# Attention scores as half-height matmuls, issued four at a time into shared PSUM banks

## The edit

The scores of two heads that share 128 rows are no longer made with zeros in the other head's rows. Each score is a matmul on 64 rows of `q_st` and `k_st`, at row 0 or row 64 of the array. `q_st` is half as wide, its zeros and their memsets go. Four scores are issued together every fourth slot, right behind `pv`, which moves one slot later. Three score banks and two transpose banks become five shared banks: each group of four scores takes four, rotating by one from group to group; the transposes use the fifth and, once its maximum is done, the group's first. The maxima of a group run in its slots 0, 0, 1 and 2. `T` has eight buffers. In the final step's tail the same banks are reused under the new names. The core of the diff:

```diff
@@ -38,10 +38,12 @@
 GROUPS = C * G
 HP = AH // 2
 PRE = 3
-RING = 4
+RING = 8
 LAG = 3
-PV = HG + LAG
-OUT = AH + LAG
+QUADS = UNITS // HG
+MAX_AT = (0, 0, 1, 2)
+PV = HG + LAG + 1
+OUT = AH + LAG + 1
 EVAC_DVE = (1, 5, 7, 11, 15)
 NT = 8
 PD = 32
@@ -226,7 +228,7 @@
 WHEN = schedule()
 
 M_BANKS = 2
-S_BANKS = 3
+A_BANKS = HG + 1
 M_TILES = {}
 for _slot in WHEN["pe"]:
     for _s, _b in _slot:
@@ -315,7 +317,7 @@
         ams = [sb(f"am_{i}", [P, C, S]) for i in range(2)]
 
 
-        q_st = sb("q_st", [P, 2, AH, P], F32R)
+        q_st = sb("q_st", [P, 2, HP, P], F32R)
         k_st = sb("k_st", [P, HP, S], F32R)
         T = sb("T", [P, RING, S])
         nmx = sb("nmx", [P, RING])
...
@@ -359,7 +360,7 @@
-            k_in0=16 * 8, k_in1=16 * 8, k_in2=16 * 8, k_in3=16 * 8, q_in0=16 * 16, q_in1=16 * 16, score=UNITS, row_max=UNITS, probs=UNITS, turned=UNITS, evac_act=C * (AH - len(EVAC_DVE)), evac_dve=C * len(EVAC_DVE),
+            k_in0=16 * 8, k_in1=16 * 8, k_in2=16 * 8, k_in3=16 * 8, q_in0=16 * 16, q_in1=16 * 16, score=QUADS, row_max=UNITS, probs=UNITS, turned=UNITS, evac_act=C * (AH - len(EVAC_DVE)), evac_dve=C * len(EVAC_DVE),
@@ -432,6 +433,18 @@
         def unit(u):
             return u // AH, u % AH
 
+        def score_bank(a, u):
+            n, i = divmod(a * UNITS + u, HG)
+            return pb[(n + i) % A_BANKS]
+
+        def turn_bank(a, u):
+            n, i = divmod(a * UNITS + u + LAG, HG)
+            return pb[(n if i % 2 else n + HG) % A_BANKS]
+
+        def product_bank(i):
+
+            return score_bank(LAST, UNITS - 1) if i % 2 else turn_bank(LAST, UNITS - 5)
+
         def evac_by(u):
             return "evac_dve" if u % AH in EVAC_DVE else "evac_act"
 
@@ -477,7 +490,7 @@
                     for r, hl in enumerate((0, 0, 1, 1)):
                         src = q_d[b, c, hl].rearrange("(n h d) s -> h d n s", h=2, d=AD)
                         for h in range(2):
-                            sp.dma_start(q_st[(4 * h + r) * AD:(4 * h + r + 1) * AD, c % 2, :, :].rearrange("p (n h) i -> p h n i", h=2)[:, h, :, :].bitcast(F32), src[h]).then_inc(sems[f"q_in{c % 2}"], 16)
+                            sp.dma_start(q_st[(4 * h + r) * AD:(4 * h + r + 1) * AD, c % 2, :, :].bitcast(F32), src[h]).then_inc(sems[f"q_in{c % 2}"], 16)
 
                 load_x(0)
                 for (dst, src), loaded in sp_loads:
...
@@ -734,23 +747,32 @@
                             ins = mm(bank(stg, b)[:, 0:E], OnT[:, kt, :], wo[:, kt, :], kt == 0, kt == KE - 1)
                         ins.then_inc(full(stg, b), 1)
 
-                def score(a, u):
-                    qt, h = unit(u)
-                    if h == 0:
+                def score(a, n):
+
+                    qt, g = divmod(n, G)
+                    if g == 0:
                         pe.wait_ge(sems[f"q_in{qt % 2}"], at(f"q_in{qt % 2}", a, 16 * 8 * (qt // 2 + 1)))
-                    if qt == 0 and h % HG == 0:
-                        pe.wait_ge(sems[f"k_in{h // HG}"], at(f"k_in{h // HG}", a, 16 * 8))
-                    pe.wait_ge(sems["row_max"], at("row_max", a, u + 1 - S_BANKS))
-                    if a == 0 and u == 0:
-                        pe.wait_ge(setup["zeros"], 4)
-                    mm(ps[(a * UNITS + u) % S_BANKS][:, :], q_st[:, qt % 2, h, :], k_st[:, h // 2, :], True, True).then_inc(sems["score"], 1)
+                    if qt == 0:
+                        pe.wait_ge(sems[f"k_in{g}"], at(f"k_in{g}", a, 16 * 8))
+                    pe.wait_ge(sems["row_max"], at("row_max", a, HG * n))
+                    last = HG * n - LAG - 2
+                    pe.wait_ge(sems[evac_by(last)], at(evac_by(last), a, evac_at(last)))
+                    for j in range(HG):
+                        rows, pair = slice(P // 2 * (j % 2), P // 2 * (j % 2 + 1)), (HG * g + j) // 2
+                        ins = pe.matmul(score_bank(a, HG * n + j)[:, :], q_st[rows, qt % 2, pair, :], k_st[rows, pair, :], start=True, stop=True, tile_position=(P // 2 * (j % 2), 0))
+                    ins.then_inc(sems["score"], 1)
 
                 def turn(a, u):
 
                     pe.wait_ge(sems["probs"], at("probs", a, u + 1))
-                    pe.wait_ge(sems[evac_by(u - 2)], at(evac_by(u - 2), a, evac_at(u - 2)))
+                    n, i = divmod(u + LAG, HG)
+                    if i == 1:
+                        pe.wait_ge(sems["row_max"], min(at("row_max", a, HG * n + 1), B * UNITS))
+                    else:
+                        was = u - 1 if i == 0 else u - 2
+                        pe.wait_ge(sems[evac_by(was)], at(evac_by(was), a, evac_at(was)))
                     for kt in range(C):
-                        ins = pe.transpose(pt[u % 2][:, kt * P:(kt + 1) * P], T[:, u % RING, kt * P:(kt + 1) * P], ident[:, :])
+                        ins = pe.transpose(turn_bank(a, u)[:, kt * P:(kt + 1) * P], T[:, u % RING, kt * P:(kt + 1) * P], ident[:, :])
                     ins.then_inc(sems["turned"], 1)
 
                 def pv(a, n):
...
@@ -809,16 +832,14 @@
 
                 for s_ in range(SLOTS):
                     a, u = divmod(s_ - LEAD, UNITS)
-                    if 0 <= a < B and u % 2 == 0:
-                        score(a, u)
-                    b, v = divmod(s_ - LEAD - LAG, UNITS)
-                    if 0 <= b < B:
-                        turn(b, v)
-                    if 0 <= a < B and u % 2 == 0:
-                        score(a, u + 1)
-                    a, v = divmod(s_ - LEAD - PV, UNITS)
-                    if 0 <= a < B and v % HG == 0:
-                        pv(a, v // HG)
+                    b, v = divmod(s_ - LEAD - PV, UNITS)
+                    if 0 <= b < B and v % HG == 0:
+                        pv(b, v // HG)
+                    if 0 <= a < B and u % HG == 0:
+                        score(a, u // HG)
+                    a, v = divmod(s_ - LEAD - LAG, UNITS)
+                    if 0 <= a < B:
+                        turn(a, v)
                     a, v = divmod(s_ - LEAD - OUT - 1, UNITS)
                     if 0 <= a < B and v % AH == 0:
                         turn_out(a, v // AH)
...
@@ -1405,16 +1423,16 @@
                     if u == 0:
                         dve.wait_ge(sems["score_bias"], at("score_bias", a, 16))
                     dve.wait_ge(sems["turned"], at("turned", a, u + 1 - RING))
-                    dve.wait_ge(sems["score"], at("score", a, u + 1))
-
-
-                    dve.tensor_tensor_reduce(T[:, u % RING, :], ps[(a * UNITS + u) % S_BANKS][:, :], ams[a % 2][:, qt, :], -1.0, 3e38, ALU.add, ALU.min, nmx[:, u % RING:u % RING + 1]).then_inc(sems["row_max"], 1)
+                    dve.wait_ge(sems["score"], at("score", a, u // HG + 1))
+
+
+                    dve.tensor_tensor_reduce(T[:, u % RING, :], score_bank(a, u)[:, :], ams[a % 2][:, qt, :], -1.0, 3e38, ALU.add, ALU.min, nmx[:, u % RING:u % RING + 1]).then_inc(sems["row_max"], 1)
 
                 def evac(a, v):
                     n = v // HG
                     dve.wait_ge(sems["turned"], at("turned", a, v + 1))
                     dve.wait_ge(sems["pv"], at("pv", a, n - 1))
-                    dve.tensor_copy(PT[:, n % 2, v % HG, :, :].rearrange("p k i -> p (k i)"), pt[v % 2][:, :]).then_inc(sems["evac_dve"], 1)
+                    dve.tensor_copy(PT[:, n % 2, v % HG, :, :].rearrange("p k i -> p (k i)"), turn_bank(a, v)[:, :]).then_inc(sems["evac_dve"], 1)
 
                 def norm_heads(a, qt):
                     dve.wait_ge(sems["sums_turned"], at("sums_turned", a, qt + 1))
@@ -1430,8 +1448,9 @@
 
                 for s_ in range(SLOTS):
                     a, u = divmod(s_ - LEAD, UNITS)
-                    if 0 <= a < B:
-                        take_max(a, u)
+                    for i, slot in enumerate(MAX_AT):
+                        if 0 <= a < B and u % HG == slot:
+                            take_max(a, u - slot + i)
                     a, v = divmod(s_ - LEAD - LAG, UNITS)
                     if 0 <= a < B and evac_by(v) == "evac_dve":
                         evac(a, v)
...
```

More of the change, by code:

```diff
@@ L337, in build @@
         seg_w = [ap.rearrange("p (j k e) -> p j k e", j=P // SEG, k=KE) for ap in (
-            ams[0][:, :, :].rearrange("p c s -> p (c s)"), tsz[:, :], ams[1][:, :, :].rearrange("p c s -> p (c s)"), T[:, :, :].rearrange("p r s -> p (r s)"))]
+            ams[0][:, :, :].rearrange("p c s -> p (c s)"), tsz[:, :], ams[1][:, :, :].rearrange("p c s -> p (c s)"), T[:, 0:HG, :].rearrange("p r s -> p (r s)"))]
         b_f = x3[:, :, :, :].rearrange("p o h d -> p (o h d)")[:, 0:BLOCKS * E].rearrange("p (k e) -> p k e", e=E)
@@ L345, in build @@
         pm = [ctx.enter_context(nc.psum_tensor(f"pm{i}", [P, 512], F32)) for i in range(M_BANKS)]
-        ps = [ctx.enter_context(nc.psum_tensor(f"ps{i}", [P, 512], F32)) for i in range(S_BANKS)]
-        pt = [ctx.enter_context(nc.psum_tensor(f"pt{i}", [P, 512], F32)) for i in range(2)]
```

(21 more changed lines are left out.)

## What the kernel has to compute

```python
Q, K, V = heads(query, Wq, bq), heads(key, Wk, bk), heads(value, Wv, bv)
scores = jnp.einsum('bhqd,bhkd->bhqk', Q, K) / jnp.sqrt(jnp.float32(D))
scores = scores + adj[None, None, :, :]
scores = jnp.where(mask == 0, jnp.float32(-jnp.inf), scores)
weights = jax.nn.softmax(scores, axis=-1)
out = jnp.einsum('bhqk,bhkd->bhqd', weights, V)
```

## The kernel as it stood

| | before |
|---|---|
| median of 3 runs | 1234.2 us (1232.78 to 1237.24) |
| profiled execution, span | 1230.4 us |
| TensorE (PE) matmul busy | 1123.4 us, 91% |
| TensorE weight load (PEld) busy | 833.1 us, 68% |
| VectorE (DVE) busy | 1008.8 us, 82% |
| ScalarE (ACT) busy | 780.5 us, 63% |
| GpSimd (POOL) busy | 640.0 us, 52% |
| score matmuls, 512 of 128x512 | 258.2 us, 505 ns each |
| row maxima, 512 | 348.2 us, 685 ns each |
| exponentials, 512 | 369.3 us, 724 ns each |
| transposes of the probabilities, 2048 | 310.7 us |

### Profiler output for the unedited kernel

The page is one execution under the profiler, slowest core; times in us unless marked ns, Lnnn a source line. Parts: engine busy times, 40 slices in busy tenths (PEclk is TensorE's granted clock), DMA queues, the critical chain, the costliest instruction groups (busy, mean ns, idle before and its releaser), DMA issues. The chain is left out here.

```text
span 1230.4 us, 29926 instructions
## 1 busy us (share of the span) xinstructions
PE 1123.4 (91%) x10292; PEld 833.1 (68%) x10292; DVE 1008.8 (82%) x2536; ACT 780.5 (63%) x1452; POOL 640.0 (52%) x561
## 2 busy tenths in 40 slices
PE   4578999999999999999999999999999999987797
PEld 2346677777777677777777676767877676765554
DVE  5867888888879887888878887888788887878686
ACT  2224776767776677667676676767566676677532
POOL 4563576337832584446742783457542783330376
PEclk9789999999999999999999999999999999999999
DMA  7053105400523024400631034301431033252013
GB/s 213 0 120 83 49 10 143 125 27 27 129 83 91 27 71 95 134 6 27 155 94 54 27 94 100 110 9 59 122 96 52 27 86 77 71 163 95 14 33 139
DMA packets 101812, 96.52 MB, mean 78 GB/s; under 512 B 17341, under 2 KB 76992, under 8 KB 100896
## 3 DMA queue, kind: packets, MB, share of 16 engines
q1 hardware_dynamic: 92912, 76.42, 20.9%
q0 software_dynamic: 6528, 17.57, 6.3%
q10 hardware_dynamic: 2224, 0.62, 0.2%
HBM read 71.49 MB, written 27.26 MB: 80 GB/s over the span
## 5 line engine op out<-in xcount | busy, mean ns | idle before, releaser
L1005 ACT ACTIVATE T<-T,nmx 128x512 f32<-128x512 f32 x512 | 369.3, 724 | 203.0 <-DVE nmx L1411 200.3
L1411 DVE CUSTOM_DVE_ANT_0 T<-ps,am 128x512 f32<-128x512 f32 x512 | 348.2, 685 | 83.2 <-PE ps L557 80.9
L753 PE MATMUL pt<-ident,T 128*128 128x128 f32 x2048 | 310.7, 274 | 19.0 <-ACT PT L967 18.0
L753 PEld LDWEIGHTS pt<-ident,T 128*128 128x128 f32 x2048 | 247.2, 141 | 96.3 <-issue 40.4
L557 PE MATMUL ps<-k_st,q_st 128*128 128x512 f32 x512 | 258.2, 505 | 10.1 <-DMA q_st<-q_d 9.6
L967 ACT COPY PT<-pt 128x512 f32<-128x512 f32 x352 | 201.9, 574 | 16.7 <-PE pt L753 16.6
L1500 POOL TENSOR_TENSOR dmask<-triu,dA 128x1024 fp32r<-128x1024 f32 x64 | 133.2, 2147 | 49.8 <-DVE dA L1207 49.7
L772 PE MATMUL po<-PT,va 128*17 128x128 f32 x4096 | 137.8, 275 | 16.0 <-issue 8.3
L772 PEld LDWEIGHTS po<-PT,va 128*17 128x17 f32 x4096 | 102.5, 97 | 39.5 <-issue 38.2
L1538 POOL TENSOR_TENSOR rr<-se,nhalf 128x1 f32<-128x1 f32 x32 | 21.3, 664 | 204.9 <-DVE se L1293 194.2
L1475 POOL TENSOR_TENSOR xc<-xc,ygT 128x512 f32<-128x512 f32 x90 | 119.0, 1322 | 13.4
(11 more groups left out here) (231 smaller groups left out, 1974.0 us busy)
## 6 DMA issues: line engine op xcount, KB each, us to landing
k_st<-k_d SPq DMA_DIRECT2D x256, 64.0 KB, 2.2
q_st<-q_d SPq DMA_DIRECT2D x256, 64.0 KB, 2.4
am<-in_mask SPq DMA_DIRECT2D x8, 1024.0 KB, 5.5
k_d<-kp SPq DMA_DIRECT2D x32, 256.0 KB, 2.6
am<-in_adj POOLq DMA_DIRECT2D x8, 1024.0 KB, 10.7
q_d<-qp SPq DMA_DIRECT2D x128, 64.0 KB, 1.6
xio<-in_x SPq DMA_DIRECT2D x8, 512.0 KB, 4.5
xio<-in_ctxT SPq DMA_DIRECT2D x8, 512.0 KB, 4.1
```

What stands on the lines that cost most here:

```text
L753: ins = pe.transpose(pt[u % 2][:, kt * P:(kt + 1) * P], T[:, u % RING, kt * P:(kt + 1) * P], ident[:, :])
L1005: act.activation(T[:, u % RING, :], T[:, u % RING, :], ACT.Exp, bias=nmx[:, u % RING:u % RING + 1], scale=-1.0).then_inc(sems["probs"], 1)
L1411: dve.tensor_tensor_reduce(T[:, u % RING, :], ps[(a * UNITS + u) % S_BANKS][:, :], ams[a % 2][:, qt, :], -1.0, 3e38, ALU.add, ALU.min, nmx ...
```

## Timing with the edit

Run time went up by 5.4%.

The times are medians, with the lowest and the highest run. The changed kernel takes 1302.7 us (1299.5 to 1304.7, 4 runs) against 1235.4 us (1232.8 to 1237.2, 4 runs) for the kernel before: ratio 1.0536, 95% interval 1.0508 to 1.0563. It is 5.4% slower, where 1180 us was forecast.

The account below looks back on a forecast made before the run. TensorE was taken as the bound, VectorE close behind. Saving 0.73 us in each of 128 groups makes 93 us, of which some 60%, 55 us, was expected to arrive: 1180 us, 1140 to 1222 in 8 of 10 cases.

Parts of the forecast that it names:

- four scores at once: On VectorE: getting four scores together was named as a return for the tighter coupling; no size given.
- The size of the saving: On TensorE, the four scores of a group: 0.73 us less in each of 128 groups, 93 us in all.
- The burst itself: Four scores on TensorE: about 1.28 us before, 0.96 back to back, about 0.55 if two row halves stream together.
- TensorE bounds the middle of the kernel: Middle of the kernel: TensorE busy 144.0 of 150 us, VectorE close behind with 127.2.
- nearly all of it on TensorE's path: Of the 93 us saved, nearly all shortens TensorE's path; some 60%, 55 us, was expected to reach the end.
- The coupling tightens: Scores wait for all four maxima of the group before, a transpose for its group's first maximum; no separate size.
- The bad case: Hand-over stalls TensorE about 1 us in each of 128 groups, halves gain only 41 us: near 1300 us; slower 0.09.
- The stage tables suited the old order: Stage tables interleaved with the attention: they stay as they were, where they suited the old order; no size given.

## Review

### Why the prediction was wrong

**The main cause.** The change moved the products with the values from the end of their slot to the head of the next one, and with them, one slot later, the copy of the finished sums by ScalarE, its transposes on TensorE and their normalisation. That move alone, made in the kernel before with its old scores and banks, took it to 1273.7 us, ratio 1.0321 (1.0285 to 1.0356). This is 37.5 us of the 67.3 us that the change lost. The prediction gave the move no term. No work was added; what grew is waiting. The exponential in front of ScalarE's copy now needs a score issued right behind the products, and TensorE's matmuls wait 21.5 us for the copy instead of 1.0 (11.9 in the changed kernel). The time that VectorE's row maxima wait for scores rose from 80.9 to 121.0 us; the changed kernel shows 127.3. That the products stand ahead of the scores is not the reason: they already did in the kernel before, in 126 of 128 groups. How the 37.5 us divide between the later products and the later sums was not tried.

**The order inside the burst's slot.** In the changed kernel all four scores stand behind the 1.0 us of products. Issuing them ahead, as neither the kernel before nor the change did, gave back 20.0 us (1302.7 to 1282.7) and halved the maxima's waiting to 60.5 us. The prediction counted "four scores at once" as a help to VectorE, but in one group of the trace its first maximum began 1.88 us after the products.

**The size of the saving.** This term failed too: 0.73 us of TensorE's time per group, 93 us in all, were forecast, and about 0.2 us per group, some 25 us, came of it (7.8 us of work per group before, 7.6 after, a rough estimate from the distances between starts; other ways of making it give 0.1 to 0.5). The burst itself was priced nearly right. Four scores were forecast to hold the array for 0.55 us on halves, 0.96 back to back at full height, 1.28 as before; they measured 0.66 on halves and, at full height in the changed kernel, 1.03. The overlap was right in kind, and worth 33.8 us there (1336.5 us at full height, 1302.7 on halves), about 30 by the ratios. What had no term is the work around the scores. Four transposes with a full-height score behind them take 0.35 us and the score 0.32, together 0.67; without the score the transposes take 0.44 to 0.49 in front of most other work. So a score taken away from behind transposes gave back some 0.2 us, not 0.32. A pair on halves also begins later behind full-height work: 0.53 us after four transposes where a full-height score begins after 0.35. With pairs on halves in the old order and the old banks the kernel took 1248.2 us, ratio 1.0072 (1.0035 to 1.011): no gain, and TensorE's busy time rose from 1123.4 to 1132.4 us. Behind the products, where the burst stands in the changed kernel, there is no such delay: the scores begin 1.00 us after the products in both kernels. Why the neighbour matters was not tried by itself.

**"TensorE bounds the middle of the kernel", so the saving is "nearly all of it on TensorE's path".** The runs bear this out in part. At full height in the changed kernel TensorE had 47 us more to do, and 30 to 34 us of it were seen. In the kernel before it is not tested, since the run with pairs on halves gave TensorE no less to do. What the sum lacked is that the same path also lengthens by waiting, by some 0.7 us per group in the same estimate (9.00 us per group after, 8.50 before).

**"The coupling tightens."** Named rightly, but not where the loss lies. The prediction feared the wait for all four maxima of the group before; letting each score wait for its own bank alone, with the scores first and a signal from each, changed 1274.8 to 1272.8 us. The wait of a transpose for the first maximum of its group, put into the kernel before, cost 6.8 us, ratio 1.0047 (1.0021 to 1.0072). Letting each score signal by itself, not the fourth for all, gave 7.9 us, with overlapping intervals. The bad case priced a stall of 1 us per group, 128 us less 41 gained. By its own terms that ends at 1321 us, not "near 1300". The measured 1302.7 us lies near the figure it gave, but by luck: that stall is not what happened.

**"The stage tables suited the old order."** This was said in half a sentence and deserved a price. Moving the stages one slot earlier against the attention (those behind it one slot later) took the variant with early scores from 1274.8 to 1416.7 us, with no work added, part of it through a lower granted clock. It shows how much a slot can cost, not what the change's own shift of the products against the tables did. The forecast range from 1140 to 1222 us had no room for such shifts, and the case for slower was built on a hand-over that hardly cost.

**What stays open.** With scores first, a signal from each and a wait for its own bank only, the kernel still takes 1272.8 us, 2.65% over the kernel before. In it TensorE waits 26.7 us for queries (9.6 in the kernel before) and 13.8 us for the copy of the sums (1.0 before), which points at the slot by which the products and all behind them moved. The products back in their old slot, with the four scores kept together, was not tried. The parts are from different kernels, and their sum need not be the whole.

### What to carry to other kernels

When work moves in an in-order queue, follow what hangs on it through the other engines: a move by one slot, with no work added, cost 37.5 us here, more than the 34 us at most that the overlap of the row halves brought. Price an instruction that is taken out by the same stretch with it and without it, not by the distance from its start to the next: the score behind four transposes held the queue for 0.32 us and gave back about 0.2. The cheap test is the saving alone in the old order, which here gave nothing. And where a timetable interleaves two chains, a shift of one slot is a change of its own, to be measured by itself before anything is built on it.

### What was not expected of the hardware

- Two 64-row matmuls of 512 columns on different halves of the array take 0.51 us together, one takes 0.50.
- Such a pair begins later behind full-height work than a full-height score does: 0.53 us instead of 0.35 after four transposes, 0.31 instead of 0.14 after two. Behind the products both begin after 1.00 us.
- The same four float32 transposes are 0.35 us from start to next start in front of a full-height score, 0.44 to 0.49 in front of most other matmuls, and 0.53 in front of a pair of 64-row scores. What a matmul costs in a mixed stream is not its length alone.
